# Relative attention: the q and k copies of ScalarE over steps 9 to 15, and the transposed probabilities kept as (query, head)

**Trace summary.** How to read it: one execution, slowest core, us unless ns; L and a number is a source line. 1 busy time by engine, 2 the same in 40 slices (tenths; PEclk the granted TensorE clock), 3 DMA queues, 4 the chain that set the end, 5 groups by cost and what they waited for, 6 DMA issues and landing times. The chain is left out here.

```text
span 4678.3 us, 120083 instructions
## 1 busy us (share of the span) xinstructions
PE 4183.1 (89%) x40024; PEld 2939.9 (63%) x40024; DVE 3197.1 (68%) x11744; ACT 2653.5 (57%) x6717; POOL 875.1 (19%) x667
## 2 busy tenths in 40 slices
PE   4888887989989699999999997879999999999887
PEld 3666664667766466666666663447777777777643
DVE  6888886557665555555655557976666666666699
ACT  4898985312223366666666662346666666666532
POOL 2221212223222333333333332100000000000011
PEclk9999998989999899999999999999999999999999
DMA  5334332000000111221111110000000000000000
GB/s 100 36 36 37 35 36 28 0 8 0 0 3 0 19 23 24 25 25 23 22 22 22 22 23 14 0 19 2 1 1 1 1 1 1 1 1 1 10 16 18
DMA packets 137245, 76.95 MB, mean 16 GB/s; under 512 B 10896, under 2 KB 135216, under 8 KB 136368
## 3 DMA queue, kind: packets, MB, share of 16 engines
q1 hardware_dynamic: 136880, 72.44, 12.6%
HBM read 14.74 MB, written 4.19 MB: 4 GB/s over the span
## 5 line engine op out<-in xcount | busy, mean ns | idle before, releaser
L2121 PE MATMUL banks<-r_kt,r_spread 128*32 128x256 f32 x8224 | 617.0, 390 | 57.7 <-ACT r_prob L1920 37.4
L1920 ACT ACTIVATE r_prob<-banks,r_nmax 128x256 f32<-128x256 f32 x1026 | 463.3, 521 | 326.8 <-DVE r_nmax L2003 318.3
L2003 DVE TENSOR_REDUCE r_nmax<-banks 128x2 f32<-128x512 f32 x513 | 353.3, 689 | 348.5 <-PE banks L2127 335.6
L779 DVE CUSTOM_DVE_ANT_0 c_sc<-banks,c_mask 128x128 f32<-128x128 f32 (+1 forms) x1028 | 322.0, 350 | 275.4 <-PE banks L874 268.6
L709 ACT ACTIVATE c_prob<-c_sc,c_nmax 128x128 f32<-128x128 f32 (+1 forms) x1026 | 454.9, 450 | 89.7 <-DVE c_nmax L779 53.3
L373 ACT ACTIVATE a_prob<-a_sc,a_nmax 128x256 f32<-128x256 f32 x1026 | 450.0, 504 | 48.5 <-DVE a_nmax L445 41.7
L445 DVE CUSTOM_DVE_ANT_0 a_sc<-banks,a_bias 128x256 f32<-128x256 f32 x1028 | 388.0, 417 | 115.0 <-PE banks L545 98.2
L874 PE MATMUL banks<-c_k,c_q 128*128 128x128 f32 (+1 forms) x2060 | 446.2, 340 | 0.2 <-DVE c_nmax L779 0.2
L204 POOL TENSOR_TENSOR g_xh<-x_stream,moments 128x512 f32 (+1 forms) x36 | 37.5, 1043 | 1727.7 <-DVEq L1097 1317.0
L2010 DVE COPY r_pt<-banks 128x512 f32<-128x512 f32 x256 | 275.2, 1075 | 123.6 <-PE banks L2137 123.6
L874 PEld LDWEIGHTS banks<-c_k,c_q 128*128 128x128 f32 x2060 | 288.1, 191 | 78.4 <-issue 69.3
(11 more groups left out here) (284 smaller groups left out, 8742.7 us busy)
## 6 DMA issues: line engine op xcount, KB each, us to landing
a_stack<-a_parts SPq DMA_DIRECT2D x408, 64.0 KB
r_stack<-r_parts SPq DMA_DIRECT2D x408, 64.0 KB
x_stream<-in_x SPq DMA_DIRECT2D x8, 512.0 KB, 7.3
a_bias<-in_a_bias SPq DMA_DIRECT2D x4, 1024.0 KB, 8.6
out<-x_stream SPq DMA_DIRECT2D x16, 256.0 KB, 2.3
g_w<-in_g_w SPq DMA_DIRECT2D x2, 512.0 KB
f_w<-in_f_w SPq DMA_DIRECT2D x4, 128.0 KB
g_w_in<-in_g_in SPq DMA_DIRECT2D x2, 256.0 KB
```

Of the source, the lines that this page charges most:

```text
L779: ins = nc.vector.tensor_tensor_reduce(out=sc[:, at, span], in0=ps_s[:, s % 2, span], in1=in1, scale=1.0, scalar=BIG, op0=ALU.add, op1=ALU ...
L1920: ins = nc.scalar.activation(prob[:, s % 2, i, :], ps_s[:, s % 2, i * SEQ:(i + 1) * SEQ], ACT.Exp, bias=nmax[:, s % 2, i:i + 1], scale=-1.0)
L2003: nc.vector.tensor_reduce(nmax[:, s % 2, :], ps_s[:, s % 2].rearrange("p (i k) -> p i k", i=2), AX.X, ALU.min).then_inc(m_done, 1)
L2121: nc.tensor.matmul(ps_s[row:row + width, s % 2, i * SEQ:(i + 1) * SEQ], spread[:, u, q0 + j].rearrange("p h t -> p (h t)"), kt[:, u, :], s ...
```

**Old kernel.**

| | us |
|---|---|
| time, median of 3 runs | 4665.85 |
| lowest and highest | 4654.99 to 4668.62 |
| the profiled execution: its time | 4680.36 |
| its span | 4678.3 |
| TensorE busy, matmul | 4183.1 (89%) |
| TensorE busy, weight load | 2939.9 (63%) |
| VectorE busy | 3197.1 (68%) |
| ScalarE busy | 2653.5 (57%) |
| GpSimd busy | 875.1 (19%) |

**Task.**

```python
def _L1_attn_a_ref(x, Wq, bq, Wk, bk, Wv, bv, Wo, bo, rel_emb):
    nh = NUM_HEADS
    hd = H // nh
    Q = proj(Wq, bq)
    K = proj(Wk, bk)
    V = proj(Wv, bv)
    rel_idx = jnp.clip(pos[None, :] - pos[:, None], -MAX_REL_POS, MAX_REL_POS) + MAX_REL_POS
    E = rel_emb[rel_idx]
    scores = (jnp.einsum('bnqd,bnkd->bnqk', Q, K) + jnp.einsum('bnqd,qkd->bnqk', Q, E)) * inv_sqrt_d
    attn = jax.nn.softmax(scores, axis=-1)
    out = jnp.einsum('bnqk,bnkd->bnqd', attn, V)
    out = out.transpose(0, 2, 1, 3).reshape(B, S, H)
    return out @ Wo.T + bo
x = x + _L1_attn_a_ref(_layernorm(x, axis=-1), ...)
```

**Modification.**

`pt` changes from (tile, head and tile of queries, query) to (tile, query, head and tile of queries), so a copy writes 256 adjacent elements for each tile of keys, and the value matmul reads its 256 columns as 2 times 128 elements at a distance of NH * TPB = 32 elements (128 bytes). The q and k work of batch n + 2 is cut in pieces: transpose of x in step 8 (was 9), its copy in step 9 (was 10), the projections in step 10 (was 11), the copies of q in steps 11 and 13 and of k in step 15 (was 14 for k and the plain q, 15 for the split q). GpSimd's split now waits for q alone (`q_sb`), and the scores of a batch wait for k (`qk_sb`).

```diff
--- before.py
+++ after.py
@@ -1802,7 +1802,7 @@
         va = sb("va", [P, 2, TPB, NH, VW])
         nmax = sb("nmax", [P, 2, 2])
         prob = sb("prob", [P, 2, 2, SEQ])
-        pt = sb("pt", [P, TPB, NH * TPB, P])
+        pt = sb("pt", [P, TPB, P, NH * TPB])
         ot = sb("ot", [P, NG, SEQ])
         rec, att, att_t, delta = sb("rec", [P, TPB * NH]), sb("att", [P, TPB, D]), sb("att_t", [P, SEQ]), sb("delta", [P, TPB, D])
         fresh, summed, added, add, measure, close = updater(c, ctx, "r_")
@@ -1812,8 +1812,8 @@
 
         weights, preset, bq_ready, table_chain, table_done, pool_chain, dve_chain = (
             sem(n) for n in ("weights", "preset", "bq_ready", "table_chain", "table_done", "pool_chain", "dve_chain"))
-        xh_done, xt_ps, xt_sb, qk_ps, v_ps, qk_sb, v_sb, parts_done, stacked, spread_done = (
-            sem(n) for n in ("xh_done", "xt_ps", "xt_sb", "qk_ps", "v_ps", "qk_sb", "v_sb", "parts_done", "stacked", "spread_done"))
+        xh_done, xt_ps, xt_sb, qk_ps, v_ps, qk_sb, v_sb, q_sb, parts_done, stacked, spread_done = (
+            sem(n) for n in ("xh_done", "xt_ps", "xt_sb", "qk_ps", "v_ps", "qk_sb", "v_sb", "q_sb", "parts_done", "stacked", "spread_done"))
         s_ready, m_done, e_done, t_done, ce_done, co_done, av_done, o_done, f_ps, f_done, at_ps, at_sb, y_ps, y_used = (
             sem(n) for n in ("s_ready", "m_done", "e_done", "t_done", "ce_done", "co_done", "av_done", "o_done", "f_ps", "f_done",
                              "at_ps", "at_sb", "y_ps", "y_used"))
@@ -1823,10 +1823,10 @@
         table32, table_rest = (prob[:, k].rearrange("p i k -> p (i k)")[:, 0:REL_W] for k in range(2))
         table_parts = [stack[:, 1, 2 * k:2 * k + 2].rearrange("p h q -> p (h q)")[:, 0:REL_W] for k in range(3)]
         def to_pt(s):
-            return pt[:, :, :, s * 2 * UQ:(s + 1) * 2 * UQ].rearrange("p k m q -> p k q m")
+            return pt[:, :, s * 2 * UQ:(s + 1) * 2 * UQ, :].rearrange("p k q m -> p k (q m)")
 
         def from_ps(s):
-            return ps_t[:, s % 2].rearrange("p (k q m) -> p k q m", k=TPB, m=NH * TPB)
+            return ps_t[:, s % 2].rearrange("p (k c) -> p k c", k=TPB)
 
         take_roots, take_rstd = rstd_steps(c, "r_", double=False)
         block = ctx.enter_context(nc.Block())
@@ -1862,7 +1862,7 @@
             nc.gpsimd.memset(va[:, :, :, :, DH:DH + 1], 1.0).then_inc(preset, 1)
 
             def split(n, u):
-                pool.wait_ge(qk_sb, n + 1)
+                pool.wait_ge(q_sb, n + 1)
                 if later(n):
                     pool.wait_ge(stacked, STACK * n)
                 if later(n, 2):
@@ -1892,24 +1892,28 @@
                     act.wait_ge(v_ps, n - 1)
                 nc.scalar.activation(xt[:, u], ps_xt, ACT.Copy).then_inc(xt_sb, 1)
 
-            def copy_qk(n, u):
-                act.wait_ge(qk_ps, n + 1)
-                if later(n):
-                    act.wait_ge(spread_done, n)
-                    act.wait_ge(stacked, STACK * n)
+            def copy_split(n, dst):
+
+                for side in range(2):
+                    own_tile = slice(side * P, (side + 1) * P)
+                    nc.scalar.activation(dst[:, side, own_tile], ps_qk[:, own_tile], ACT.Identity, bias=bqk[:, 0:1], scale=scale)
+
+            def copy_q(n, part):
+                if part == 0:
+                    act.wait_ge(qk_ps, n + 1)
+                    if later(n):
+                        act.wait_ge(spread_done, n)
+                    copy_split(n, split_q)
+                else:
+                    if later(n):
+                        act.wait_ge(stacked, STACK * n)
+                    copy_split(n, parts[:, 0])
+                    nc.scalar.activation(qt[:, :], ps_qk[:, 0:SEQ], ACT.Identity, bias=bqk[:, 0:1], scale=scale).then_inc(q_sb, 1)
+
+            def copy_k(n, u):
                 if later(n, 2):
                     act.wait_ge(s_ready, STEPS * (n - 1))
-                nc.scalar.activation(kt[:, u, :], ps_qk[:, SEQ:2 * SEQ], ACT.Identity, bias=bqk[:, 1:2])
-                nc.scalar.activation(qt[:, :], ps_qk[:, 0:SEQ], ACT.Identity, bias=bqk[:, 0:1], scale=scale)
-
-            def copy_split_q(n):
-
-                for dst in (split_q, parts[:, 0]):
-                    for side in range(2):
-                        own_tile = slice(side * P, (side + 1) * P)
-                        ins = nc.scalar.activation(dst[:, side, own_tile], ps_qk[:, own_tile], ACT.Identity,
-                                                   bias=bqk[:, 0:1], scale=scale)
-                ins.then_inc(qk_sb, 1)
+                nc.scalar.activation(kt[:, u, :], ps_qk[:, SEQ:2 * SEQ], ACT.Identity, bias=bqk[:, 1:2]).then_inc(qk_sb, 1)
 
             def exps(n, s):
                 h = n * STEPS + s
@@ -1952,26 +1956,28 @@
                     if s == 0 and later(n):
                         outputs(n - 1)
                     if s == 1 and not later(n):
-                        copy_qk(1, 1)
-                        copy_split_q(1)
+                        copy_q(1, 0)
+                        copy_q(1, 1)
+                        copy_k(1, 1)
                     if s % 2 == 0 and s:
                         copy_pt(n, s - 1)
                     if s == 4 and later(n):
                         copy_att(n - 1)
-                    if s == 10:
+                    if s == 9:
                         copy_xt(n + 2, u)
-                    if s == STEPS - 2:
-                        copy_qk(n + 2, u)
+                    if s in (11, 13):
+                        copy_q(n + 2, (s - 11) // 2)
                     if s == STEPS - 1:
-                        copy_split_q(n + 2)
+                        copy_k(n + 2, u)
 
             copy_xt(0, 0)
             act.wait_ge(weights, n_weights)
             nc.scalar.mul(bqk[:, 0:1], bqk[:, 0:1], scale).then_inc(bq_ready, 1)
             act.wait_ge(bq_ready, 1)
             act.wait_ge(preset, 5)
-            copy_qk(0, 0)
-            copy_split_q(0)
+            copy_q(0, 0)
+            copy_q(0, 1)
+            copy_k(0, 0)
             copy_xt(1, 1)
             exps(0, 0)
             each_pair(act, c["batches"], batch)
@@ -2112,6 +2118,7 @@
                 if s == 0:
                     pe.wait_ge(stacked, STACK * (n + 1))
                     pe.wait_ge(spread_done, n + 1)
+                    pe.wait_ge(qk_sb, n + 1)
                 if s >= 2 or later(n):
                     pe.wait_ge(e_done, h - 1)
                 for i in range(2):
@@ -2150,7 +2157,7 @@
                 for k in range(TPB):
                     for j in range(GH):
                         ins = nc.tensor.matmul(ps_o[j * VW:(j + 1) * VW, g % 2, (g // 2) * SEQ:(g // 2 + 1) * SEQ],
-                                               va[:, u, k, g * GH + j, :], pt[:, k, (g * GH + j) * TPB:(g * GH + j + 1) * TPB, :].rearrange("p t q -> p (t q)"),
+                                               va[:, u, k, g * GH + j, :], pt[:, k, :, (g * GH + j) * TPB:(g * GH + j + 1) * TPB].rearrange("p q t -> p t q"),
                                                start=k == 0, stop=k == TPB - 1, tile_position=(0, j * VW))
                 ins.then_inc(av_done, 1)
 
@@ -2189,9 +2196,9 @@
                         transpose_att(n - 1)
                     if s == 6 and later(n):
                         project_out(n - 1)
-                    if s == 9:
+                    if s == 8:
                         transpose_x(n + 2)
-                    if s == 11:
+                    if s == 10:
                         project_qk(n + 2, u)
                         project_v(n + 1, 1 - u)
 
```

**Outcome.** Change in run time: +2.2%.

The changed kernel took 4766.17 us (median of 4 runs, 4758.1 to 4769.37), the kernel before 4661.41 us beside it: a ratio of 1.0222, 95% interval 1.0200 to 1.0244. It is slower by 105 us.

The account below looks back on a forecast made before the run. The prediction took TensorE to bound the relative attention stage. From 4665.85 us it subtracted 40 for shorter boundary waits and 5 for cheaper copies, with the strided read free: about 4621 us, range 4595 to 4730.

Parts of the forecast that it names:

- The price of the strided read: Value matmuls on TensorE: 2048 passes, 121.2 us in all, fetch columns at a 128-byte stride; no cost entered in the sum.
- a free read: Value matmuls: the strided moving read costs nothing extra, since f32 columns already stream slowly (389 ns a pass); taken as likelier.
- the prediction's own second case: Value matmuls: the strided read takes twice the time, adding 121 us, kernel near 4742 us; slower was given 0.34.
- 31.4 us of waits put down to ScalarE: Batch boundary, before the score matmuls: TensorE idles 31.4 us until ScalarE's exponentials, delayed by q and k copies.
- The 2.71 us: Batch boundary: the worst single TensorE wait, behind the q and k copies issued in steps 14 and 15.
- 14.5 us before the values put down to ScalarE's last copy: Before the value matmuls: TensorE waits 14.5 us, labelled "issue", for ScalarE's last copy of the transposed probabilities.
- What the spread is worth: Batch boundary: q and k copies spread over steps 11, 13 and 15; about 40 us of at most 45.9 go.
- The cheaper copies: Contiguous probability copies: about 0.5 us less per ScalarE copy, 129 us busy time, VectorE alike; perhaps 5 us gained.

Follow-up runs that it names:

- run 410: Not a run's label: 410 ns a pass for a contiguous read, from the changed kernel with value matmuls reading 256 adjacent elements; ratio 0.9961.

**Why the prediction was wrong.**

The forecast was 4621 us, a gain of 45 us; the kernel took 4766.17 us against 4661.41, a ratio of 1.0222. **The main cause is the strided read of the value matmuls.** Each of their passes streams 256 f32 columns, one at a time, 128 bytes apart. A pass grew from 389 to 658 ns and the 2048 of them from 121.2 to 253.6 us of the engine that bounds the stage. Shorter waits took some 20 us off again. Four runs show the cause. The new layout alone, with q and k copied as before, gave a ratio of 1.0218. The old layout with the rest of the change gave 0.9984. The new layout, read in contiguous runs of 256, gave 0.9961. The same bytes read in adjacent pairs gave 0.9975.

Point by point:

- **The price of the strided read.** This is the step that failed the forecast: its term in the sum was put at nothing. The prediction took a free read as likelier, because an f32 column already streams slowly. A slow column isn't slack: where the projection of q was made to read with a stride, contiguous f32 columns went by at 0.85 ns and single ones at 1.6 ns. The prediction had a hint and named the case: 32 strided weight columns load in 191 ns, 32 contiguous ones in 110 (of another type, bf16 against f32), and at twice the time the values would add 121 us and the kernel end near 4742 us. They added 132.4 us, and with a smaller gain on the other side the time came out beyond even that. The stated range ended at 4730 us, short of the prediction's own second case. One f32 at each stop cost 658 ns a pass, two adjacent ones 425, a contiguous run 410. The Trainium skill, page "Advanced Engine Details and Errata", section "SBUF Cachelines", says that SBUF has lines of 16 bytes and that at least two hits on a line are needed to absorb the access latency. The runs agree with that. By that rule the free read was the unlikely case.
- **31.4 us of waits put down to ScalarE.** The prediction believed the releaser's name ("ACT r_prob") and expected the spread of the q and k copies to take nearly all of it. In the trace of the kernel before, the exponentials that TensorE needed had ended 2.85 us before it went on, in the trace after 2.63 us. The 14 waits in the loop were 35.8 us before, two of them under another releaser, and still 29.2 us after. With four batches in an iteration of the loop in place of two, and nothing else changed, the wait came 6 times in place of 14, and the kernel ran at 0.9974. The wait belongs to the loop's edge. It comes once per iteration, which the trace of before showed too, had its spacing of 75 us been set against a batch of 37. The 2.71 us that the prediction took for the worst of these waits was nearly so; the longest is 2.75.
- **14.5 us before the values put down to ScalarE's last copy.** This held. At all 18 such waits in the kernel before, that copy ends 0.1 or 0.2 us before the values start (once at 1790.89 us, the values at 1790.99), and VectorE's last one some 2.5 us before. The wait fell to 0.7 us with the whole change, and to about 1.2 us with either half of it alone: with the cheaper copy, and with the q and k copies moved out of its way.
- **What the spread is worth.** About 40 us was forecast; with the old layout kept it gave 4659.93 against 4663.36 us, no difference that can be told from none. About 15 us were won in front of the values and at the loop's edges. In that trace 13 of 14 loop edges were followed by a stretch at half the clock, in the kernel before 6 of 14, about 1.5 us each, which gives back an estimated 10 us. Executions of the two kernels at the same mean clock differ by 17 to 18 us, which suggests that the spread does pay where the clock doesn't take it back. That isn't shown.
- **The cheaper copies.** About 0.5 us per ScalarE copy was forecast and 0.48 us came (1088 to 606 ns). VectorE was to save a like amount, 129 us, and saved 80 (1075 to 762 ns). They were said to be worth 5 us, since neither engine bounds the stage; the kernel with the new layout read contiguously was 5 us faster than the one with the old layout, a difference within what the two are uncertain by.

**What to carry to other kernels.**

Before a layout is turned to please the engine that writes it, look at who reads it and which of the two bounds the stage: here ScalarE was busy 84 us less and VectorE 61, both engines with slack, and 132 us were added to the value matmuls on the one without. If the moving operand (the one that streams through TensorE) can't be contiguous, keep at least two adjacent f32 at each stop. And compare a wait's spacing with the batch and with the loop, and the end of the named releaser with the restart of the engine, before a wait is put down to that releaser.

**What the runs showed of the hardware that was not expected.**

- A moving operand read one f32 at a time at 128 bytes' distance streams at about half the pace of a contiguous one (1.6 against 0.85 ns a column in one stream; 64 passes in 7.7 to 8.1 us against 3.66 us in four column groups at once). In pairs of adjacent columns most of that is gone (64 passes in 4.05 us).
- The edge of a loop costs TensorE 2.0 to 2.8 us idle here, and with twice the code in an iteration 2.8 to 3.4 us.
- After that idle time the granted clock falls to 1.2 GHz at some edges and stays at 2.4 GHz at others: in the kernel before at 6 of 14, in the changed kernel at 4, with the layout put back at 13, with the new layout read contiguously at 11. What decides it stays open.
